# Mamba stage of a hybrid network: B products and C products of two neighbouring states per instruction, group sums on ScalarE

## What was changed

The four pB banks become one tensor, and VectorE's B product covers states J and J+1 in one instruction of 128 x 896 wherever the second isn't state 7 or 15; those two pairs keep a product of one state. GpSimd's product with C covers J and J+1 too and waits for the scan of both. Of the group norm, VectorE keeps only the sum of the moments; the division by the number of positions, the square of the mean, the variance, the clamp and the bias become ScalarE activations, and the group matmul stands two states earlier.

```diff
-    MOMENTS_AT, GROUP_AT, VAR_AT, RSTD_AT, BIAS_AT, NORM_AT, CLEAR_AT = 60, 66, 68, 70, 72, (80, 84), 86
+    MOMENTS_AT, GROUP_AT, VAR_AT, RSTD_AT, NORM_AT, CLEAR_AT = 60, 64, 66, 68, (80, 84), 86
...
-        pB = [ctx.enter_context(nc.psum_tensor(f"mb_pB{i}", [P, 512], F32)) for i in range(NDB)]
+        pB = ctx.enter_context(nc.psum_tensor("mb_pB", [P, NDB, 512], F32))
...
+            def take_moments(b):
+                after(a, norm_r, 2 * b)
+                a.wait_ge(g_ps, b + 1)
+                a.activation(gv[:, 0:2], pC[:, 0:2], ACT.Identity, scale=1.0 / HW).then_inc(var_s, 1)
+
             def rstd(b):
-                a.wait_ge(g_r, b + 1)
-                a.activation(rs[:, 0:1], gv[:, 2:3], ACT.Ln).then_inc(rs_l, 1)
+                if b == 0:
+                    a.wait_ge(pad_r, 3)
+                a.wait_ge(var_s, 4 * b + 1)
+                a.activation(gv[:, 3:4], gv[:, 0:1], ACT.Square).then_inc(var_s, 1)
+                a.activation(gv[:, 5:6], gv[:, 0:1], ACT.Identity, scale=-1.0).then_inc(var_s, 1)
+                a.wait_ge(var_s, 4 * b + 3)
+                a.activation(gv[:, 2:3], gv[:, 3:4], ACT.Relu, bias=gv[:, 1:2], scale=-1.0).then_inc(var_s, 1)
+                a.wait_ge(var_s, 4 * b + 4)
+                a.activation(rs[:, 0:1], gv[:, 2:3], ACT.Ln, bias=gv[:, 6:7]).then_inc(rs_l, 1)
                 a.wait_ge(rs_l, b + 1)
                 a.activation(rs[:, 1:2], rs[:, 0:1], ACT.Exp, scale=-0.5).then_inc(rs_r, 1)
+                a.wait_ge(rs_r, b + 1)
+                a.activation(gv[:, 4:5], rs[:, 1:2], ACT.Identity, scale=gv[:, 5:6]).then_inc(nb_r, 1)
...
-                v.tensor_reduce(mom[:, :], sums[0:C, :, :], AX, ALU.add).then_inc(mean_s, 1)
-                v.wait_ge(mean_s, b + 1)
-                v.tensor_scalar(mom[:, :], mom[:, :], 1.0 / HW, None, ALU.mult).then_inc(e_r, 1)
-
-            def variance(b):
-                v.wait_ge(g_ps, b + 1)
-                v.tensor_copy(gv[:, 0:2], pC[:, 0:2]).then_inc(var_s, 1)
-                v.wait_ge(var_s, 3 * b + 1)
-                v.tensor_tensor(gv[:, 3:4], gv[:, 0:1], gv[:, 0:1], ALU.mult).then_inc(var_s, 1)
-                v.wait_ge(var_s, 3 * b + 2)
-                v.tensor_tensor(gv[:, 2:3], gv[:, 1:2], gv[:, 3:4], ALU.subtract).then_inc(var_s, 1)
-                v.wait_ge(var_s, 3 * b + 3)
-                v.tensor_scalar(gv[:, 2:3], gv[:, 2:3], 0.0, 1e-5, ALU.max, ALU.add).then_inc(g_r, 1)
-
-            def norm_bias(b):
-                after(v, norm_r, 2 * b)
-                v.wait_ge(rs_r, b + 1)
-                v.scalar_tensor_tensor(gv[:, 4:5], gv[:, 0:1], -1.0, rs[:, 1:2], ALU.mult, ALU.mult).then_inc(nb_r, 1)
+                v.tensor_reduce(mom[:, :], sums[0:C, :, :], AX, ALU.add).then_inc(e_r, 1)
...
-                v.wait_ge(b_r, spread(J) + 1)
-                wide = pB[J % NDB][:, 0:CH]
-                v.tensor_tensor(wide, wide, du[:, g % 2, :], ALU.mult).then_inc(dbu_r, 1)
+                if is_own(J + 1):
+                    v.wait_ge(b_r, spread(J) + 1)
+                    wide = pB[:, J % NDB, 0:CH]
+                    v.tensor_tensor(wide, wide, du[:, g % 2, :], ALU.mult).then_inc(dbu_r, 1)
+                else:
+                    v.wait_ge(b_r, spread(J) + 2)
+                    wide = pB[:, J % NDB:J % NDB + 2, 0:CH]
+                    v.tensor_tensor(wide, wide, du[:, g % 2, :].unsqueeze(1).to_broadcast([P, 2, CH]), ALU.mult)\
+                        .then_inc(dbu_r, 2)
...
-                if 0 <= J < TT and not is_own(J):
+                if 0 <= J < TT and J % 2 == 0:
                     input_term(J)
                 if 0 < J <= TT:
                     scan(J - 1)
...
-                after(g_eng, y_r, J - NPR + 1)
+                after(g_eng, y_r, J - NPR + 2)
                 if n % GRP == 0:
                     g_eng.wait_ge(c_in[n // GRP], 16 * g + 16)
-                g_eng.wait_ge(scan_r, J + 1)
-                g_eng.tensor_tensor(prod[:, J % NPR, :], h[:, n, :], cs[:, n, :], ALU.mult).then_inc(prod_r, 1)
+                g_eng.wait_ge(scan_r, J + 2)
+                g_eng.tensor_tensor(prod[:, J % NPR:J % NPR + 2, :], h[:, n:n + 2, :], cs[:, n:n + 2, :], ALU.mult)\
+                    .then_inc(prod_r, 2)
...
-                if J >= 0:
-                    product(J)
+                if J >= 0 and J % 2 == 1:
+                    product(J - 1)
```

More of the change, by code:

```diff
@@ L945, in mamba @@
     gated, out_ps, added, nb_r, norm_r = sems("gated", "out_raw", "x1", "norm_bias", "normed")
-    raw_in, lev_r, x0_r, e_r, g_ps, var_s, g_r, rs_l, rs_r, x2_r, xres_in, stored, sq_r, pad_r = sems(
-        "raw_in", "levels", "x0", "moments", "group_raw", "var_step", "group_var", "group_log", "group_rstd", "xn",
+    raw_in, lev_r, x0_r, e_r, g_ps, var_s, rs_l, rs_r, x2_r, xres_in, stored, sq_r, pad_r = sems(
+        "raw_in", "levels", "x0", "moments", "group_raw", "var_step", "group_log", "group_rstd", "xn",
         "x0_kept", "x1_stored", "squares", "pads")
-    mean_s = S.sem("mb_mean_step")
     with ExitStack() as ctx:
@@ L966, in mamba @@
         sums, mom, junk = sb("sums", [P, 2, NCH]), sb("mom", [C, 2]), sb("junk", [C, CH])
-        gv, rs = sb("gv", [P, 5]), sb("rs", [P, 2])
+        gv, rs = sb("gv", [P, 7]), sb("rs", [P, 2])
         pJ = [ctx.enter_context(nc.psum_tensor(f"mb_pJ{i}", [P, 512], F32)) for i in range(3)]
@@ L1147, in decay @@
                     after(a, scan_r, J - NDB + 1)
-                    a.activation(pB[J % NDB][:, 0:CH], delta[:, g % 2, :], ACT.Exp, scale=S.Aneg[:, n:n + 1])\
+                    a.activation(pB[:, J % NDB, 0:CH], delta[:, g % 2, :], ACT.Exp, scale=S.Aneg[:, n:n + 1])\
                         .then_inc(own_exp, 1)
@@ L1194, in _ @@
                         square(b, c)
+                b = image_at(J, VAR_AT)
+                if b is not None:
+                    take_moments(b)
                 b = image_at(J, RSTD_AT)
@@ L1281, in _ @@
             v.memset(xn[:, 0:2], 0.0).then_inc(pad_r, 1)
+            v.memset(gv[:, 6:7], 1e-5).then_inc(pad_r, 1)
             for J in range(FIRST, TT + N_ST):
-                if 0 <= J < TT and not is_own(J):
+                if 0 <= J < TT and J % 2 == 0:
                     input_term(J)
@@ L1301, in _ @@
                     moments(b)
[L1302 to L1307, removed]
                 b = image_at(J, CLEAR_AT)
@@ L1336, in project_bc @@
                 if g < NCH or g % NCH == 5:
-                    pe.wait_ge(var_s, 3 * min(g // NCH + (g % NCH >= 5), S.B - 1) + 1)
+                    pe.wait_ge(var_s, 4 * min(g // NCH + (g % NCH >= 5), S.B - 1) + 1)
                 after(pe, part_r, 3 * g)
@@ L1368, in spread_b @@
                 after(pe, scan_r, J - NDB + 1)
-                pe.matmul(pB[J % NDB][:, 0:CH], S.sel_bc[:, n - sum(m < n for m in OWN), :], bc[:, g % 2, :], start=True,
+                pe.matmul(pB[:, J % NDB, 0:CH], S.sel_bc[:, n - sum(m < n for m in OWN), :], bc[:, g % 2, :], start=True,
                           stop=True).then_inc(b_r, 1)
```

## The program it belongs to

```python
def _gn(v, G=32, eps=1e-05):
    g = v.reshape(B_, G, C_ // G, H_, W_)            # 32 images, 64 channels, 56 x 56
    m, s = jnp.mean(g, axis=(2, 3, 4), keepdims=True), jnp.var(g, axis=(2, 3, 4), keepdims=True)
    return ((g - m) / jnp.sqrt(s + eps)).reshape(v.shape)

# x = x + mamba(_gn(x)), with 128 inner channels d and 16 states n, for each position of 3136:
deltaA = jnp.exp(jnp.einsum('bld,dn->bldn', delta, A))
deltaBu = jnp.einsum('bld,bln,bld->bldn', delta, Bm, u)
def step(state, inp):
    dA, dBu, c_t = inp
    state = dA * state + dBu
    y = jnp.einsum('bdn,bn->bd', state, c_t)
    return (state, y)
```

## Baseline

| what | value |
|---|---|
| median of 3 runs | 11703.47 us (11700.35 to 11703.53) |
| profiled execution, its span | 11702.27 us, 11700.5 us |
| busy, whole span | PE 84%, VectorE 74%, ScalarE 61%, GpSimd 63% |
| busy from 4000 to 5000 us, inside the Mamba stage | PE 885.50, VectorE 998.63, ScalarE 697.14, GpSimd 874.11 us |
| granted TensorE clock from 1000 to 6500 us | 1.00 |
| VectorE scans (three operand forms), mean | 1131, 1070 and 1136 ns |
| VectorE B product, 3136 of them, mean | 606 ns |
| GpSimd C product, 3584 of them, mean | 1134 ns |

### Profiler output for the unedited kernel

How to read it: one execution, slowest core, us unless ns; L and a number is a source line. 1 busy time by engine, 2 the same in 40 slices (tenths; PEclk the granted TensorE clock), 3 DMA queues, 4 the chain that set the end, 5 groups by cost and what they waited for, 6 DMA issues and landing times. The chain is left out here.

```text
span 11700.5 us, 149046 instructions
## 1 busy us (share of the span) xinstructions
PE 9832.0 (84%) x43519; PEld 4067.0 (35%) x43519; DVE 8689.6 (74%) x12058; ACT 7160.5 (61%) x12501; POOL 7371.8 (63%) x6572
## 2 busy tenths in 40 slices
PE   2647888888888888888888889959988869889989
PEld 1313333333333333333333345533344432222222
DVE  7878999999999999999999965562244434444444
ACT  0276776767677676767767657734555545555555
POOL 2407888888888888888888865522222225455545
PEclk9868999999999999999999999979988879999999
DMA  4444545555454555555455432216411115555555
GB/s 147 194 191 160 177 172 176 173 177 176 175 176 172 176 174 177 176 174 175 172 176 178 167 106 95 93 56 211 154 50 51 45 55 134 140 133 143 137 136 128
DMA packets 305354, 1719.62 MB, mean 147 GB/s; under 512 B 44753, under 2 KB 109854, under 8 KB 253214
## 3 DMA queue, kind: packets, MB, share of 16 engines
q1 hardware_dynamic: 300180, 1709.17, 45.5%
q10 hardware_dynamic: 4394, 1.13, 0.0%
HBM read 1467.29 MB, written 217.16 MB: 144 GB/s over the span
## 5 line engine op out<-in xcount | busy, mean ns | idle before, releaser
L1450 POOL TENSOR_TENSOR mb_hC<-mb_state,mb_C 128x448 f32<-128x448 f32 x3584 | 4020.3, 1134 | 731.3 <-DVE mb_state L1271 710.1
L1378 PE MATMUL mb_pY<-mb_hC,ident 128*128 128x448 f32 x7168 | 3245.9, 539 | 0.5 <-POOL mb_hC L1450 0.4
L1271 DVE TENSOR_TENSOR_SCAN mb_state<-mb_dA,mb_state,mb_pB 128x448 f32<-128x448 f32 x2688 | 3028.5, 1131 | 1.0
L1154 ACT ACTIVATE mb_dA<-mb_delta,Aneg 128x448 f32<-128x448 f32 x3136 | 1971.0, 657 | 489.2 <-DVE mb_delta L1246 434.7
L1255 DVE TENSOR_TENSOR mb_pB<-mb_pB,mb_du 128x448 f32<-128x448 f32 x3136 | 1900.2, 606 | 0.6 <-PE mb_pB L1369 0.4
L2702 POOL TENSOR_TENSOR me_t<-me_t,me_y 128x448 f32<-128x448 f32 x896 | 1050.9, 1173 | 1113.0 <-DVE me_y L2691 1113.0
L1369 PE MATMUL mb_pB<-mb_bc,sel_bc 96*128 96x448 bf16 x3136 | 1108.7, 354 | 666.6 <-DVE mb_state L1271 662.7
L2594 ACT ACTIVATE me_hid<-me_pH,moe_b 128x448 f32<-128x448 f32 x1792 | 1032.7, 630 | 902.4 <-PE me_pH L2539 902.0
L1378 PEld LDWEIGHTS mb_pY<-mb_hC,ident 128*128 128x128 f32 x7168 | 1365.4, 191 | 342.2 <-issue 243.4
L2691 DVE SCALAR_TENSOR_TENSOR me_y<-me_pY,moe_b,me_cwide 128x448 f32<-128x448 f32 x896 | 611.2, 682 | 1118.9 <-PE me_pY L2548 1079.2
L1369 PEld LDWEIGHTS mb_pB<-mb_bc,sel_bc 96*128 96x128 bf16 x3136 | 300.5, 96 | 2362.5 <-issue 2221.8
(11 more groups left out here) (503 smaller groups left out, 15577.5 us busy)
## 6 DMA issues: line engine op xcount, KB each, us to landing
mb_C<-mamba_c SPq DMA_DIRECT2D x896, 896.0 KB, 4.4
me_cwide<-expert_weights SPq DMA_DIRECT2D x224, 896.0 KB, 10.3
mb_B<-mamba_c SPq DMA_DIRECT2D x224, 448.0 KB, 4.3
xe_x<-in_x_dram SPq DMA_DIRECT2D x16, 1568.0 KB, 6.5
dw_x<-in_x_dram SPq DMA_DIRECT2D x16, 1568.0 KB, 9.1
h_conv<-dw_h SPq DMA_DIRECT2D x16, 1568.0 KB, 6.1
hs_h<-h_conv SPq DMA_DIRECT2D x16, 1568.0 KB, 8.3
h_pointwise<-pw_h SPq DMA_DIRECT2D x16, 1568.0 KB, 5.1
```

The source lines that it names most:

```text
L1154: a.activation(dA[:, k % NDA, :], delta[:, g % 2, :], ACT.Exp, scale=S.Aneg[:, n:n + 1]).then_inc(exp_r, 1)
L1271: v.tensor_tensor_scan(h[:, n, :], *terms, h[:, n, CH - 1:CH] if g % NCH > 0 else 0.0, ALU.mult, ALU.add)\
L1378: pe.matmul(pY[:, 0:CH], S.ident[:, :], prod[:, J % NPR, :], start=False, stop=(n == N_ST - 1)).then_inc(y_r, 1)
L1450: g_eng.tensor_tensor(prod[:, J % NPR, :], h[:, n, :], cs[:, n, :], ALU.mult).then_inc(prod_r, 1)
```

## Measured

Run time went up by 0.61%.

The kernel after takes 11766.56 us (median of 5 runs, 11765.53 to 11784.43) against 11701.38 us before, a ratio of 1.0061 with a 95% interval of 1.0050 to 1.0072. The forecast was 11600 us, with 11540 to 11690 as its range.

A forecast was written before the change was run, and what follows sets the result against it. The prediction took VectorE, 99.9% busy in the Mamba stage, as the bound. Gains of 75 us (group sums) and 67 us (pairs) less 45 us of waiting made about 100 us: 11600 us, range 11540 to 11690.

The forecast's parts named there:

- term for TensorE's lateness: Mamba stage: GpSimd starts u about 1.1 us later, moving projections and B matmuls back; 0.2 us waiting per chunk, 45 us lost.
- the group sums that leave VectorE: Group-norm small operations move from VectorE to ScalarE: 2.4 us per image, times 31 images, 75 us gained.
- the pairs: VectorE's B products: 12 of 14 per chunk become 6 pairs, each saving 0.05 us fixed cost, 67 us gained.
- The claim that one scan covers the second matmul: A pair's second B matmul, 0.35 us after a scan frees the bank, fits within one 1.14 us scan unless TensorE is late.
- strongest way to a slower kernel: All 8 products in a chunk wait 0.2 us for their second matmul: 358 us against 142 gained, about 11920 us.

## Afterwards

### Why the prediction was wrong

**What went wrong, outright.** The change is slower because VectorE's paired B product waits twice in most chunks, before states 8 and 9 and before states 10 and 11, for the B matmul of its second state, which comes too late in TensorE's fixed order. With u made ahead of GpSimd's paired product and the output projection issued one state later, and all else of the change kept, these waits are gone and the kernel takes 11550.01 us in place of 11766.56. So the two waits cost 217 us, 0.97 us per chunk over 224 chunks. The step of the forecast that failed is its term for TensorE's lateness, 45 us.

**The gains came out about as forecast.** The forecast took 75 us for the group sums that leave VectorE and 67 us for the pairs. In the trace before, the small operations that left held VectorE's queue 1.60 us and 0.73 us in nearly every image, 74 us over the 31 images of the stage. (The forecast took 0.81 us for the second, which is its busy time; its last 0.08 us overlap with the next instruction.) With VectorE's products single again and the rest of the change kept the kernel took 11614.76 us, 84 us below the 11699.12 us of before. GpSimd's pairs are in that run too, and what made the 10 us beyond 74 is not shown. The pairs are worth the difference between that kernel and the one without waits, 11614.76 - 11550.01 = 65 us, or 0.048 us each; the forecast's 0.05 us stood for 0.53 less 0.47, which is 0.06. Together, from 11698.10 us before to 11550.01 us, the gains are 148 us against the 142 us forecast.

**The term for TensorE's lateness was too small: 45 us forecast, 217 us measured.** It had two parts.
- The forecast saw that GpSimd makes u later, behind a product of two states, and that the projections and B matmuls move back; it allowed 0.2 us per chunk. With GpSimd's products single again the kernel took 11671.76 us, so this part costs 94.8 us, 0.42 us per chunk. With u made ahead of the paired product instead, the gain was 73.5 us, and 93 us where the output projection had been moved too. The mechanism was right, its size half of what it is.
- The forecast did not look at TensorE's order behind that point. Between the B matmuls of states 9 and 11 stand three sums, another B matmul and the output projection, 3.63 us of work, while VectorE reaches its next pair after 3.09 us. With single products the B matmul of state 11 was needed only one product and one scan later, some 1.6 us, which hid this. The trace before has the same stretch, 3.62 us (4052.54 to 4056.16):

```profile
4055.27 0.96 PE L1363 MATMUL mb_pJ<-mb_yv,outw_t 128*64 128x448 f32 x2
...
4056.16 0.36 PE L1369 MATMUL mb_pB<-mb_bc,sel_bc 96*128 96x448 bf16 x1
...
4056.74 0.60 DVE L1255 TENSOR_TENSOR mb_pB<-mb_pB,mb_du 128x448 f32<-128x448 f32 x1
...
4058.31 0.60 DVE L1255 TENSOR_TENSOR mb_pB<-mb_pB,mb_du 128x448 f32<-128x448 f32 x1
```

There the B matmul of state 11 ends at 4056.52, 1.79 us ahead of that state's own product (4058.31) but only 0.22 us ahead of the product of state 10 (4056.74), where a pair needs it. With the output projection issued one state later alone the kernel took 11643.00 us: 123.6 us less than the change, 0.55 us per chunk.

**The claim that one scan covers the second matmul held only where TensorE is on time.** The forecast counted from the scan that frees the bank: 0.35 us for the matmul, within one scan of 1.14 us. It named TensorE's order as the exception "once per chunk"; it was twice. Its strongest way to a slower kernel, all 8 products of a chunk waiting 0.2 us, was not what happened: 2 of 8 waited, for about twice as long, and the time landed between the forecast and the 11920 us of that case.

**Why VectorE could not make it up.** It had been busy 998.63 us of 1000 before and had no slack, so each idle stretch adds to the chunk. TensorE's 89% busy time said little: it works without a pause from the projection of u to the B matmul of state 11 and waits for scans elsewhere. The Trainium skill, Perfetto Trace Analysis, section Optimization Strategy, says that the same gap repeating on the engine that should be saturated can mean too little SBUF or PSUM for the next tile. The trace has the repeating gap, 0.35 and 0.45 us, but not that cause. The bank for state 11 was free at 4010.50, when the scan of state 7 ended (4009.36 + 1.14), and TensorE came to that state's B matmul only at 4011.52. With the same four banks, another order of the queues took the waits away.

### What to carry to other kernels

Joining two instructions on the full engine saved little here, 65 us in 1344 pairs or 0.05 us each, and it moved a deadline: the second input was due one product and one scan sooner. Before joining, write the producer's queue between two such inputs beside the consumer's time for the same stretch (3.63 against 3.09 us here), at the stretch where the side jobs stand closest, not at the mean busy time. Then move side jobs behind the inputs that have become urgent, and look at what follows on any engine whose instruction became twice as long.

### What the runs showed of the hardware

A wait costs more than the idle time in the trace. VectorE's scan is busy 1.13 us, but an instruction with its inputs at hand starts 1.05 us after the scan's start; this overlap of 0.08 us is lost at a wait. The trace of the change has 412 waits of VectorE for a B matmul over the whole span. Their 186.2 us of idle time and 412 x 0.08 = 33 us make an estimate of 219 us. Taking both waits away gave back 217 us by the medians, and 229 us between the two profiled executions (11784.43 and 11555.68 us).

GpSimd's product of 896 columns took 2089 ns, 179 ns less than two of 448 (1134 ns each). From start to start, where nothing had to be waited for, it was 2.05 us against 2 x 1.09 us: a pair saved GpSimd 0.13 us, more than the 0.05 us that it saved VectorE.

Some of the group-norm operations that left VectorE were long for one or two columns. VectorE's timeline before, in the first image (prepared before the stage) and in a later one:

```profile
915.58 0.16 DVE L1219 TENSOR_TENSOR mb_gv<-mb_gv 128x1 f32<-128x1 f32 x1
...
4020.87 0.24 DVE L1217 TENSOR_TENSOR mb_gv<-mb_gv 128x1 f32<-128x1 f32 x1
4021.14 1.06 DVE L1219 TENSOR_TENSOR mb_gv<-mb_gv 128x1 f32<-128x1 f32 x1
```

GpSimd's timeline around 4021 us:

```profile
4019.97 1.12 POOL L1441 TENSOR_TENSOR mb_own_dBu<-mb_du,mb_B 128x448 f32<-128x448 f32 x1
4021.06 1.13 POOL L1450 TENSOR_TENSOR mb_hC<-mb_state,mb_C 128x448 f32<-128x448 f32 x1
```

The square of the mean (L1217) and the difference (L1219), one column each, end at 4021.11 and 4022.20, when GpSimd's products end (4021.09 and 4022.19), and the difference took 1.06 us. In each of the 31 images inside the stage it took 1.05 or 1.06 us and ended within 0.03 us of a GpSimd instruction. In the first image, when GpSimd was idle, it took 0.16 us. The Trainium skill, GPSIMD Engine Reference, section 1. Specifications, says that GpSimd's SBUF interfaces are shared with VectorE, with contention for VectorE instructions with two SBUF inputs; these rows agree. The B products, with one input in PSUM, took about 0.6 us beside the same GpSimd work. Two inputs are not the only case here: the scaling of the moments, which reads one SBUF tensor of two columns, took 0.81 us and ended with a GpSimd instruction as well (4007.61 and 4007.60), against 0.16 us in the first image. So such a small operation on VectorE cost up to a GpSimd instruction's length, and that is much of the 2.33 us per image that moving them to ScalarE gained. No run moved these operations alone.
